# Attention kernel, fp32: the tiles of P interleaved in SBUF, their row sums taken by reductions over neighbouring words

**Profile.** The page is one execution under the profiler, slowest core; times in us unless marked ns, Lnnn a source line. Parts: engine busy times, 40 slices in busy tenths (PEclk is TensorE's granted clock), DMA queues, the critical chain, the costliest instruction groups (busy, mean ns, idle before and its releaser), DMA issues.

```text
span 4933.1 us, 71880 instructions
## 1 busy us (share of the span) xinstructions
PE 4491.9 (91%) x23360; PEld 3135.7 (64%) x23360; DVE 3499.3 (71%) x3640; ACT 2694.9 (55%) x2961; POOL 3250.4 (66%) x1366
## 2 busy tenths in 40 slices
PE   6899999999998998999989999899999999899996
PEld 4666666666666666666666666666666666666674
DVE  6876868667686776767767677676766868677663
ACT  3565555555555555555555555555555555555553
POOL 2676766766667676676766767676676766766664
PEclk8999999999999999999999999999999999999998
DMA  3111121121211212111111211212111121111111
GB/s 125 58 44 61 52 72 59 53 67 46 75 58 49 70 56 69 54 59 65 54 63 56 68 54 57 70 56 72 50 61 61 52 72 59 52 67 55 51 52 71
DMA packets 153567, 301.54 MB, mean 61 GB/s; under 512 B 48592, under 2 KB 58064, under 8 KB 153168
## 3 DMA queue, kind: packets, MB, share of 16 engines
q1 hardware_dynamic: 153168, 296.49, 17.9%
HBM read 253.37 MB, written 42.47 MB: 60 GB/s over the span
## 4 chain that ended last, share of the span: by engine, by line
PE 61%; issue 14%; POOL 10%; DVE 10%; ACT 3%; SPq 1%; DMA 1%; DVEq 0%; POOLq 0%; ACTq 0%
PE ps_f L475 20%; PE ps_s L577 16%; PE ps_o L605 15%; POOL p_lo L1096 6%; PE ps_f L553 4%; PE ps_x L590 3%; DVE total L865 3%; DVE x_max L838 2%; POOL a_lo L1115 2%; SPq L324 1%; POOL h_lo L1101 1%; ACT prob L712 1%; ACT p_hi L719 1%; DVE gdev L936 1%; PE ps_f L538 1%
## 5 line engine op out<-in xcount | busy, mean ns | idle before, releaser
L1096 POOL TENSOR_TENSOR p_lo<-prob,p_hi 128x1024 fp32r<-128x1024 f32 x1024 | 2702.8, 2642 | 1442.2 <-ACT p_hi L719 1431.6
L712 ACT ACTIVATE prob<-ps_s 128x1024 f32<-128x1024 f32 x1024 | 1050.9, 1026 | 2006.2 <-PE ps_s L577 1949.3
L838 DVE TENSOR_REDUCE x_max<-ps_x 128x2 f32<-128x1024 f32 x1024 | 1253.7, 1224 | 1235.6 <-PE ps_x L590 1229.9
L475 PE MATMUL ps_f<-h_hi,w_ring 128*128 128x512 f32 x3024 | 1171.6, 428 | 44.9 <-DVE V L878 30.3
L865 DVE TENSOR_TENSOR total<-total,prob 128x1024 f32<-128x1024 f32 x768 | 1175.4, 1530 | 21.8 <-ACT prob L712 21.1
L719 ACT CAST p_hi<-prob 128x1024 fp32r<-128x1024 f32 x1024 | 1076.1, 1051 | 37.6
L577 PE MATMUL ps_s<-QK 64*128 64x512 f32 x6144 | 1021.7, 438 | 51.5 <-issue 46.2
L605 PE MATMUL ps_o<-p_hi,V 128*128 128x512 f32 x2048 | 856.0, 418 | 212.9 <-POOL p_lo L1096 203.6
L605 PE MATMUL ps_o<-p_lo,V 128*128 128x512 f32 x2048 | 831.1, 406 | 0.0
L577 PEld LDWEIGHTS ps_s<-QK 64*128 64x128 f32 x6144 | 515.4, 191 | 483.9 <-issue 424.9
L475 PEld LDWEIGHTS ps_f<-h_hi,w_ring 128*128 128x128 f32 x3024 | 584.4, 193 | 328.3 <-issue 185.5
(11 more groups left out here) (110 smaller groups left out, 3306.7 us busy)
## 6 DMA issues: line engine op xcount, KB each, us to landing
w_ring<-w_scr SPq DMA_DIRECT2D x251, 512.0 KB, 3.5
x_t<-x SPq DMA_DIRECT2D x64, 512.0 KB, 4.6
R<-r_scr SPq DMA_DIRECT2D x256, 128.0 KB, 2.9
res<-x SPq DMA_DIRECT2D x120, 256.0 KB, 3.0
out<-res SPq DMA_DIRECT2D x120, 256.0 KB, 2.2
m_row<-m_T SPq DMA_DIRECT2D x1024, 0.5 KB, 1.7
x<-x SPq DMA_DIRECT2D x17, 512.0 KB, 4.4
U<-x SPq DMA_DIRECT2D x16, 512.0 KB, 3.2
```

What stands on the lines that cost most here:

```text
L475: last = nc.tensor.matmul(bank, w(wh, k), mov[:, k, cols], start=(k == 0 and j == 0), stop=(k == KT - 1 and j == 2))
L712: nc.scalar.activation(prob[:, t], ps_s[:], ACT.Exp).then_inc(exp_done, 1)
L838: nc.vector.tensor_reduce(x_max[:, :, tile, th], ps_x[:], AX, ALU.max).then_inc(xmax_done, 1)
L1096: nc.gpsimd.tensor_tensor(p_lo[:, i % 2], prob[:, i % ST], p_hi[:, i % 2].bitcast(fp32), ALU.subtract).then_inc(p_lo_done, 1)
```

**Timings so far.**

| | before |
|---|---|
| median of 3 runs | 4929.41 us |
| the profiled execution, its own time | 4934.88 us |
| its span in the profile | 4933.1 us |
| PE busy | 4491.9 us (91%) |
| DVE busy | 3499.3 us (71%) |
| POOL busy | 3250.4 us (66%) |
| ACT busy | 2694.9 us (55%) |
| granted TensorE clock, mean | 0.952 of full speed |

**Computes.**

```python
h = _group_norm(x, norm_w, norm_b)
qkv = jnp.einsum('nchw,oc->nohw', h, qkv_w) + qkv_b[None, :, None, None]
q, k, v = jnp.split(qkv, 3, axis=1)
...
attn = jnp.einsum('nhds,nhdt->nhst', q, k) * scale
attn = jax.nn.softmax(attn, axis=-1)
out = jnp.einsum('nhst,nhdt->nhds', attn, v)
out = out.reshape(N, Cc, H, W)
out = jnp.einsum('nchw,oc->nohw', out, proj_w) + proj_b[None, :, None, None]
return out + x
```

**Change tried.** The eight tiles of a half were eight contiguous blocks of 1024 words per partition. Now the first four lie interleaved in `prob_a` (word s of tile t at place 4s + t, so that neighbouring words of a tile lie 16 bytes apart), and the other four in `prob_b`, with a fifth word in each group (20 bytes apart). The exponential writes with that stride, and the copy to `p_hi` and the subtraction to `p_lo` read with it. The seven additions of a half are gone. In their place VectorE makes four reductions of 256 columns x 4 neighbouring words, which write the fifth words of `prob_b`, and then four of 256 columns x 5 words, which write `total`; `total` has one buffer instead of two. The first four run in steps 3 to 6 of a half, the others in step 7 and in steps 0 to 2 of the next half.

```diff
@@ -24,7 +24,8 @@
 LAST = N_IMG - 1
 LEAD = 12
 QH, QL, KH, KL = range(4)
-RING = ST
+GROUP = ST // 2
+PIECE = 256
 
 KQ_AT = {15: (2, 0), 1: (1, 1), 3: (1, 2), 5: (1, 3)}
 V_AT = {7: 0, 9: 1}
@@ -114,7 +115,8 @@
         w_ring = sb("w_ring", [P128, WRING, 2, KT, P128], f32r)
         QK = sb("QK", [P128, 2, 4, S], f32r)
         V = sb("V", [P128, 2, ST, 2, 2 * D], f32r)
-        prob = sb("prob", [P128, RING, 2, HALF])
+        prob_a = sb("prob_a", [P128, S, GROUP])
+        prob_b = sb("prob_b", [P128, S, GROUP + 1])
         p_hi = sb("p_hi", [P128, 2, 2, HALF], f32r)
         p_lo = sb("p_lo", [P128, 2, 2, HALF], f32r)
         a_hi = sb("a_hi", [P128, KT, S], f32r)
@@ -124,7 +126,7 @@
         U = sb("U", [P128, PAIRS, S])
         R = sb("R", [P128, HALF])
         v32 = sb("v32", [P128, HALF])
-        total = sb("total", [P128, 2, 2, HALF])
+        total = sb("total", [P128, 2, HALF])
         o_tmp = sb("o_tmp", [P128, HALF])
         res = sb("res", [P128, RES, HALF])
         m_row = sb("m_row", [P128, 2, HALF], f32r)
@@ -270,6 +272,11 @@
         def x_loads(m, k):
 
             return 2 * m + 1 if k < 2 else m + 1
+
+        def tile_of(t):
+
+            tile = prob_a[:, :, t] if t < GROUP else prob_b[:, :, t - GROUP]
+            return tile.rearrange("p (h s) -> p h s", h=2)
 
         def half_cols(hs):
 
@@ -545,13 +552,13 @@
                 nc.tensor.transpose(ps_f[0:ST, bank, P128:2 * P128], n_max[:], ident[:]).then_inc(mtrans_done, 1)
                 bank_free[bank].append((mcopy_done, H + 1))
 
-            def totals(H, hs, bank):
-
-                pe.wait_ge(sum_done, 7 * (H + 1))
+            def totals(H, bank):
+
+                pe.wait_ge(sum_done, 8 * (H + 1))
                 for hd in range(2):
                     for t in range(QT):
                         last = nc.tensor.matmul(ps_f[:, bank, hd * QT + t:hd * QT + t + 1],
-                                                total[:, hs, hd, t * P128:(t + 1) * P128], one[:], start=True, stop=True)
+                                                total[:, hd, t * P128:(t + 1) * P128], one[:], start=True, stop=True)
                 last.then_inc(total_done, 1)
                 bank_free[bank].append((rcp_done, H + 1))
 
@@ -708,15 +715,15 @@
                 act.wait_ge(scores_done, g + 1)
                 if not at_start(H):
                     act.wait_ge(p_lo_done, g - ST + 1)
-                    act.wait_ge(sum_done, 7 * H - 7 + max(t, 1))
-                nc.scalar.activation(prob[:, t], ps_s[:], ACT.Exp).then_inc(exp_done, 1)
+                    act.wait_ge(sum_done, 8 * H - (4 if t < GROUP else 0))
+                nc.scalar.activation(tile_of(t), ps_s[:], ACT.Exp).then_inc(exp_done, 1)
 
             def p_hi_unit(P, i):
                 g = P * UNITS + i
                 act.wait_ge(exp_done, g + 1)
                 if not (isinstance(g, int) and g < 2):
                     act.wait_ge(pv_done, g - 1)
-                nc.scalar.copy(p_hi[:, i % 2], prob[:, i % ST]).then_inc(p_hi_done, 1)
+                nc.scalar.copy(p_hi[:, i % 2], tile_of(i % ST)).then_inc(p_hi_done, 1)
 
             def kq_hi(P, j, idx, bank):
 
@@ -853,16 +860,25 @@
                     dve.wait_ge(m_in, 16 * ST * H)
                 nc.vector.tensor_copy(m_T[:], ps_f[0:ST, bank, P128:2 * P128]).then_inc(mcopy_done, 1)
 
-            def add_unit(P, i):
-
-                H, tile = 2 * P + i // ST, i % ST
-                dve.wait_ge(exp_done, P * UNITS + i + 1)
-                if tile > 1 or not at_start(H):
-                    dve.wait_ge(sum_done, 7 * H + tile - 1)
-                if tile == 1 and not (isinstance(H, int) and H < 2):
-                    dve.wait_ge(total_done, H - 1)
-                acc = total[:, i // ST]
-                nc.vector.tensor_tensor(acc, prob[:, 0] if tile == 1 else acc, prob[:, tile], ALU.add).then_inc(sum_done, 1)
+            def sum_first(H, k):
+
+                if k == 0:
+                    dve.wait_ge(exp_done, H * ST + GROUP)
+                if not at_start(H):
+                    dve.wait_ge(sum_done, 8 * H - 3 + k)
+                cols = slice(k * PIECE, (k + 1) * PIECE)
+                nc.vector.tensor_reduce(prob_b[:, cols, GROUP], prob_a[:, cols, :], AX, ALU.add).then_inc(sum_done, 1)
+
+            def sum_second(H, k):
+
+                dve.wait_ge(sum_done, 8 * H + k + 1)
+                if k == 0:
+                    dve.wait_ge(exp_done, (H + 1) * ST)
+                    if not at_start(H):
+                        dve.wait_ge(total_done, H)
+                cols = slice(k * PIECE, (k + 1) * PIECE)
+                nc.vector.tensor_reduce(total[:].rearrange("p h s -> p (h s)")[:, cols], prob_b[:, cols, :], AX, ALU.add
+                                        ).then_inc(sum_done, 1)
 
             def kq_lo(P, j, idx, bank):
 
@@ -1037,8 +1053,12 @@
                         xmax(P + 1, i + LEAD - UNITS)
                         if i + LEAD - UNITS in (7, 15):
                             negate_max(P + 1, (i + LEAD - UNITS) // ST)
-                    if o > 0:
-                        add_unit(P, i)
+                    if o < 3 and earlier:
+                        sum_second(H - 1, o + 1)
+                    if 3 <= o < 7:
+                        sum_first(H, o - 3)
+                    if o == 7:
+                        sum_second(H, 0)
                     small = 1 - chunk_bank(q - 1)
                     if o == 4:
                         if earlier:
@@ -1074,6 +1094,8 @@
             over_images(dve, body)
             last_half = 2 * PAIRS * N_IMG - 1
             o_add(last_half, PAIRS - 1, 1)
+            for k in range(1, 4):
+                sum_second(last_half, k)
             recip(last_half, 0, False)
             r_copy(last_half, 0)
             for c in range(PROJ):
@@ -1093,7 +1115,7 @@
                 pool.wait_ge(p_hi_done, g + 1)
                 if not (isinstance(g, int) and g < 2):
                     pool.wait_ge(pv_done, g - 1)
-                nc.gpsimd.tensor_tensor(p_lo[:, i % 2], prob[:, i % ST], p_hi[:, i % 2].bitcast(fp32),
+                nc.gpsimd.tensor_tensor(p_lo[:, i % 2], tile_of(i % ST), p_hi[:, i % 2].bitcast(fp32),
                                         ALU.subtract).then_inc(p_lo_done, 1)
 
             def h_lo_tile(m, k):
```

More of the change, by code:

```diff
@@ L247, in last_res @@
         def last_res(m):
-            return (x_t[:, 0, :], x_t[:, 1, :], prob[:, 0].rearrange("p h s -> p (h s)"), x_3[:])[m]
+            return (x_t[:, 0, :], x_t[:, 1, :], prob_a[:].rearrange("p s t -> p (s t)")[:, 0:S], x_3[:])[m]
         def last_w(m, wh, k):
@@ L441, in _ @@
             sp.wait_ge(p_lo_done, PAIRS * N_IMG * UNITS - 4)
-            sp.wait_ge(sum_done, 7 * (2 * PAIRS * N_IMG - 1) + 1)
+            sp.wait_ge(sum_done, 8 * (2 * PAIRS * N_IMG - 1) + 4)
             for m in range(KT):
@@ L653, in body @@
                             if has_prev or q > ST:
-                                totals(H - 1, 1 - i // ST, small)
+                                totals(H - 1, small)
                             if i < ST or pair_ahead:
@@ L687, in _ @@
                     claim(0)
-                    totals(last_half, 1, 0)
+                    totals(last_half, 0)
                     pe.wait_ge(o_add_done, 2 * last_half + 2)
```

**Forecast.** TensorE, busy 91% of the span, was taken as the bound; a chain about 1 us longer, less some 0.5 us of slack and shared by two steps, added about 235 us, giving 5165 us (range 4850 to 5750 us).

**Outcome.** The kernel now needs 18.6% more time.

The changed kernel takes 5846.11 us (median of 4 runs, 5840.23 to 5855.88), against 4927.15 us (median of 4 runs) for the kernel before on the same chip: a ratio of 1.186, 95% interval 1.182 to 1.190. It is slower by 919 us. The profiled execution has a span of 5841.4 us at a mean granted TensorE clock of 0.925.

The account below looks back on a forecast made before the run.

Parts of the forecast that it names:

- the chain in front of it: Exponential 1.03 us, copy 1.06 us, subtraction 3.10 us feed TensorE's p_lo; forecast to grow by about 1 us net.
- only GpSimd's read would pay for the stride: In the subtraction, a half-rate read makes one input twice as dear; the exponential and copy keep their lengths.
- The likeliest case: Whole kernel: GpSimd's strided read lengthens the chain, adding about 235 us, to 5165 us.
- a case beside it: On ScalarE, exponential and copy also double; the chain grows 2 us more, towards 5800 us.
- GpSimd's strided subtraction takes 3.6 us: Subtraction to p_lo: 2.4 us without the additions beside it becomes about 3.6 us with one strided input, an estimate.
- The way from the chain to the time: Chain growth about 1 us, less some 0.5 us of slack, shared by two steps: about 0.23 us x 1024 = 235 us.
- 0.5 us of slack: Before TensorE takes p_lo: some 0.5 us by which the chain could grow without costing time.
- one-input reductions cost VectorE as much as the additions: On VectorE, eight reductions per half replace seven additions of about 10.9 us with about equal work, so little gain there.
- a change whose stride costs nothing: Favourable case: the subtraction drops to 2.4 us, about half of TensorE's wait for it goes, giving about 4840 us.

**Why the prediction was wrong.**

The main cause of the 919 us is that ScalarE's two instructions on P, the exponential and the copy, doubled in length, because the interleaved layout puts neighbouring words of a tile 16 or 20 bytes apart. The exponential went from 1.03 us to 2.03 and 2.12 us, the copy from 1.05 us to 2.04 and 2.15 us. In a series that keeps every instruction and changes only the distance, the kernel took 4725 us at 4 bytes, 4743 us at 8 and 5722 us at 16.

- **That TensorE waits for `p_lo`, and that the change lengthens the chain in front of it (exponential, copy, subtraction): right.** TensorE's wait for `p_lo` went from 203.6 to 657.0 us. ScalarE's longer queue also reached TensorE by a way that was not forecast: TensorE's waits for Q and K, whose evacuation ScalarE begins and VectorE ends, went from 44.7 to 147.6 us.
- **That only GpSimd's read would pay for the stride: wrong, and this is the step that failed.** The likeliest case, 5165 us, left the exponential and the copy at their old lengths; that both double was only a case beside it, with a time towards 5800 us. They did double. Giving back the stride of the copy alone brought the changed kernel from 5846 to 5331 us, and giving back that of the exponential alone brought the kernel with 16 bytes from 5722 to 5299 us.
- **That GpSimd's strided subtraction takes 3.6 us: mis-sized.** It took 2.91 us. Without a stride and without additions beside it the subtraction takes 2.39 us, so the stride of one input costs 0.51 us, 22%, not half as much again. The Trainium skill ("GPSIMD Engine Reference", performance pitfalls) gives about 50% for a GpSimd read with a step over 8 bytes; for this two-input instruction, with one input strided, the trace shows less, and the measurement decides. The series took 2.39, 2.435 and 2.91 us at 4, 8 and 16 bytes, so the price begins somewhere between 8 and 16 bytes.
- **The way from the chain to the time: right in size, in part by luck.** The rule was the growth of the chain, less 0.5 us of slack, shared by two steps, times 1024 units. With the measured lengths the chain grew by 1.05 + 1.04 + 0.26 = 2.35 us; (2.35 - 0.5) / 2 x 1024 = 947 us, where 919 us were measured. But no row gives the 0.5 us: in the one unit that was read, the slack was 0.18 us, and with it the rule gives 1111 us. The rule also fails for GpSimd. Replacing its subtraction by an operation without a stride, 1.01 us shorter, gave 233 us, not the 520 us of the rule, while a microsecond off either of ScalarE's gave 0.41 to 0.48 of itself. The waits show a reason. The shorter operation on GpSimd took more off TensorE's wait for `p_lo` (657.0 to 350.6 us) than the shorter copy did (to 400.4 us), but TensorE's waits for Q and K rose to 186.8 us with it, where the shorter copy brought them to 93.4 us. How the 1024 steps divide between the chain and ScalarE's queue was not measured.
- **That one-input reductions cost VectorE as much as the additions: right.** Both take 10.8 to 10.9 us per half (eight tiles of P). But they are worth more than was allowed for. With the reductions and contiguous tiles the kernel took 4725 us, 201 us less than before, where the prediction had 4840 us for a change whose stride costs nothing (it let half of the 203.6 us go, which makes 4827 us). In that run the subtraction's median fell from 2.576 to 2.39 us and its minimum stayed at 2.33 us, so the additions had indeed been stretching it. The run also differs in taking the reciprocals of ones and in which words it adds; that all of the 201 us come from GpSimd is not shown.
- **The range, up to 5750 us: too narrow by 96 us.** It ended below the prediction's own case in which both of ScalarE's instructions double. The 5800 us given for that case do not follow from its rule either: a chain 1 + 2 = 3 us longer makes (3 - 0.5) / 2 x 1024 = 1280 us, or about 6200 us. That the 5800 us lie close to the 5846 us measured is luck.

So the kernel got about 200 us from replacing the additions by reductions (how much of it through GpSimd is not shown) and paid about 1120 us for the layout that made the reductions possible (5846 - 4725 us), if the small differences of the contiguous run, named above, are left aside.

**What to carry to other kernels.**

A layout that makes one reduction convenient is paid for by everyone who writes or reads the tile; list those instructions and price each at the new distance between neighbouring words before the gain is counted. Here ScalarE paid 0.07 us per 1024 words at 8 bytes and 1.0 us at 16, GpSimd 0.04 and 0.5 us. If an engine has no strided row in the trace, work out the time with its instructions doubled too, and let the range hold it. Look also for what else waits in that engine's queue: here the evacuations of Q and K came late with it.

**What the runs showed of the hardware.**

- ScalarE, 128 x 1024 fp32: writing (the exponential, from PSUM) took 1.03, 1.10, 2.02 and 2.12 us at 4, 8, 16 and 20 bytes between neighbours; reading SBUF (the copy, written contiguously) took 1.05, 1.12, 2.04 and 2.15 us. Reading and writing pay alike, and 20 bytes cost 0.1 us more than 16.
- A reduction on VectorE took 1.21 us for 1024 neighbouring words and 1.48 us for 1280, and the same time whether its 256 results went to words 20 bytes apart or to neighbouring ones (1213 and 1211 ns).
- GpSimd's operation on two inputs took 2.39 us with two different contiguous tiles and 1.89 us as an addition of one tile to itself; which of the two differences made it shorter was not separated.
- In the changed kernel, after a stretch with TensorE busy for 1.15 of 3.80 us, the clock was granted at 0.51 for some 3 us, and six score matmuls took 1.65 us instead of 0.97 us. So this wait for `p_lo` also made the matmuls behind it slower. It is not so behind every wait: of the 119 slices of 2 us, from 1000 to 3000 us, in which TensorE was busy for less than half, 60 had a clock below 0.8 in the slice or in the next two.
